# A new order of the work on all five engines of a fused attention and feed-forward kernel

## What was changed

Only the numbers in `AT` and the number of steps change; every instruction, its shape and its engine stay. The diff, cut to some of the kinds of work (the others are renumbered in the same way, mostly with the same neighbours):

```diff
 AT = {
-    "load_weights": (3, 8, 29, 30, 48),
-    "load_inputs": (4, 5, 6, 7),
-    "parts_out": (40, 65, 107),
-    "stacks": (23, 31, 50, 54, 82, 96, 126, 148),
+    "load_weights": (17, 18, 19, 51, 78),
+    "load_inputs": (12, 13, 14, 15),
+    "parts_out": (65, 99, 129),
+    "stacks": (41, 52, 83, 88, 114, 122, 146, 164),
...
-    "first_tiles": (25, 38),
-    "high": (14, 31, 51, 81),
-    "middle": (19, 35, 58, 97),
+    "first_tiles": (41, 61),
+    "high": (34, 51, 82, 112),
+    "middle": (38, 58, 91, 123),
...
-    "ln1_stats": (0, 10, 17, 23),
+    "ln1_stats": (11, 26, 29, 33),
...
-    "gate": (197, 204, 227, 233, 258, 263, 275, 284),
+    "gate": (202, 212, 229, 235, 255, 264, 276, 284),
...
-    "rest": (33, 56, 89),
-    "low": (38, 61, 103),
+    "rest": (56, 87, 118),
+    "low": (62, 95, 127),
...
-    "w_add": (42, 60, 122, 143, 179, 195),
-    "w_round": (40, 56, 58, 87, 114, 141, 142, 160, 169, 193, 194, 223),
+    "w_add": (70, 92, 144, 163, 183, 202),
+    "w_round": (60, 90, 91, 112, 140, 161, 162, 176, 177, 199, 200, 211),
...
-    "w_scaled": (30, 35, 80, 111, 116, 136),
-    "w_subtract": (51, 63, 129, 147, 187, 199),
-    "w_quant": (93, 98, 154, 162, 208, 229),
-    "w_amax": (13, 24, 29, 41, 54, 77),
-    "w_power": (16, 26, 37, 61, 85, 86),
-    "w_inverse": (27, 28, 59, 109, 110, 111),
+    "w_scaled": (51, 64, 132, 136, 145, 156),
+    "w_subtract": (82, 98, 151, 166, 194, 205),
+    "w_quant": (115, 121, 171, 177, 213, 232),
+    "w_amax": (42, 43, 50, 51, 87, 123),
+    "w_power": (46, 47, 79, 80, 103, 126),
+    "w_inverse": (48, 49, 125, 127, 128, 131),
...
-    "inter_inverse": (220, 221, 240, 251, 271, 277, 284, 292),
-    "first_rotation": (8, 9, 14, 15, 19, 20, 22),
+    "inter_inverse": (223, 224, 252, 253, 274, 278, 289, 294),
+    "first_rotation": (23, 30, 31, 36, 39, 40, 41),
...
 }
-STEPS = 298
+STEPS = 311
```

More of the change, by code:

```diff
@@ L72 @@
 AT = {
-    "load_weights": (3, 8, 29, 30, 48),
-    "load_inputs": (4, 5, 6, 7),
-    "parts_out": (40, 65, 107),
-    "stacks": (23, 31, 50, 54, 82, 96, 126, 148),
-    "load_max": (47, 64, 92, 118, 136, 159, 191, 206),
-    "store": (254, 283, 294, 297),
+    "load_weights": (17, 18, 19, 51, 78),
+    "load_inputs": (12, 13, 14, 15),
+    "parts_out": (65, 99, 129),
+    "stacks": (41, 52, 83, 88, 114, 122, 146, 164),
+    "load_max": (76, 97, 119, 137, 157, 174, 196, 210),
+    "store": (255, 281, 295, 310),
@@ L79 @@
     "scores_t": (
[3 rows of a table removed]
[3 rows of a table added]
     ),
     "scores": (
[3 rows of a table removed]
[3 rows of a table added]
     ),
     "pv": (
-        71, 76, 85, 87, 97, 98, 99, 108, 121, 122, 140, 141, 146, 150, 154, 155, 175, 176, 177, 181, 194, 195, 206,
-        207, 211, 212, 222, 228, 236, 240, 241, 243,
-    ),
[L93 to L103, removed]
+        92, 99, 114, 119, 127, 128, 129, 130, 155, 156, 162, 163, 178, 179, 180, 184, 196, 197, 205, 206, 225, 228,
+        234, 235, 239, 240, 246, 252, 263, 264, 265, 267,
+    ),
+    "project_qk": (16, 21, 33, 35, 45, 49, 78, 90),
@@ L104 @@
+    "project_v": (26, 29, 153, 192),
+    "turn_max": (74, 96, 121, 141, 165, 185, 216, 229),
+    "turn_out": (148, 190, 243, 269),
+    "turn_back": (157, 207, 250, 273),
+    "project_out": (174, 222, 255, 274),
+    "turn_xq": (219, 247, 270, 280),
+    "gate_up": (223, 224, 231, 238, 251, 256, 258, 261, 272, 275, 276, 278, 281, 283, 284, 286),
+    "turn_iq": (257, 266, 277, 279, 285, 288, 298, 301),
+    "down": (271, 282, 291, 304),
+    "turn_weights": (132, 145, 201, 212, 262, 268),
     "exp": (
[3 rows of a table removed]
-    ),
@@ L109 @@
-    "evacuate_qk": (8, 9, 22, 24, 33, 34, 64, 70),
-    "first_tiles": (25, 38),
-    "high": (14, 31, 51, 81),
-    "middle": (19, 35, 58, 97),
[L113 to L117, removed]
-    "gate": (197, 204, 227, 233, 258, 263, 275, 284),
-    "evacuate_iq": (235, 243, 266, 270, 285, 286, 294, 296),
@@ L120 @@
-    "evacuate_weights": (107, 121, 175, 186, 239, 245),
[3 rows of a table added]
+    ),
+    "evacuate_qk": (21, 25, 36, 40, 71, 73, 97, 98),
+    "first_tiles": (41, 61),
+    "high": (34, 51, 82, 112),
+    "middle": (38, 58, 91, 123),
+    "evacuate_v": (28, 30, 145, 177),
+    "evacuate_max": (75, 96, 117, 135, 156, 173, 196, 209),
+    "evacuate_o": (118, 126, 159, 170, 200, 213, 232, 244),
+    "evacuate_back": (150, 189, 228, 257),
+    "evacuate_xq": (198, 225, 250, 272),
+    "gate": (202, 212, 229, 235, 255, 264, 276, 284),
@@ L121 @@
+    "evacuate_iq": (234, 243, 262, 267, 286, 289, 299, 302),
+    "evacuate_weights": (128, 141, 184, 192, 239, 247),
     "max": (
[3 rows of a table removed]
[3 rows of a table added]
     ),
     "cut_max": (
-        41, 43, 44, 45, 55, 57, 58, 60, 79, 85, 87, 88, 107, 108, 109, 110, 122, 126, 127, 128, 141, 142, 143, 146,
-        168, 183, 184, 186, 193, 194, 195, 198,
-    ),
-    "ln1_stats": (0, 10, 17, 23),
[L131 to L146, removed]
@@ L147 @@
-    "inter_round": (225, 238, 247, 255, 275, 283, 288, 295),
-    "inner_quantise": (227, 239, 255, 256, 279, 284, 291, 296),
-    "finish": (254, 281, 293, 297),
-    "w_add": (42, 60, 122, 143, 179, 195),
-    "w_round": (40, 56, 58, 87, 114, 141, 142, 160, 169, 193, 194, 223),
-    "w_anchor": (36, 54, 112, 139, 150, 155),
-    "normalise_x": (3, 14, 24, 42),
-    "rest": (33, 56, 89),
-    "low": (38, 61, 103),
-    "normalise_x2": (171, 207, 243, 262),
-    "w_scaled": (30, 35, 80, 111, 116, 136),
@@ L158 @@
-    "w_subtract": (51, 63, 129, 147, 187, 199),
-    "w_quant": (93, 98, 154, 162, 208, 229),
-    "w_amax": (13, 24, 29, 41, 54, 77),
-    "w_power": (16, 26, 37, 61, 85, 86),
-    "w_inverse": (27, 28, 59, 109, 110, 111),
-    "x_power": (177, 212, 246, 264),
-    "x_inverse": (178, 214, 248, 265),
-    "inter_power": (217, 219, 239, 249, 268, 276, 282, 290),
-    "inter_inverse": (220, 221, 240, 251, 271, 277, 284, 292),
-    "first_rotation": (8, 9, 14, 15, 19, 20, 22),
-    "rope": (25, 27, 29, 46, 48, 49, 69, 72, 76),
@@ L169 @@
-    "ln1_rstd": (2, 13, 22, 40),
-    "ln2_rstd": (169, 206, 241, 261),
+        69, 70, 71, 73, 90, 91, 92, 93, 111, 112, 113, 114, 126, 129, 130, 131, 141, 142, 143, 144, 161, 162, 163,
+        164, 186, 187, 190, 193, 200, 201, 202, 203,
+    ),
+    "ln1_stats": (11, 26, 29, 33),
+    "ln1_moments": (12, 27, 34, 35),
+    "ln1_scales": (13, 28, 37, 38),
+    "invert": (143, 179, 225, 249),
+    "divide": (146, 181, 226, 254),
+    "residual": (167, 201, 232, 260),
+    "ln2_stats": (171, 208, 234, 261),
@@ new lines @@
+    "ln2_moments": (175, 209, 235, 262),
+    "ln2_scales": (178, 210, 238, 263),
+    "x_amax": (186, 215, 242, 266),
+    "x_scaled": (188, 219, 244, 269),
+    "x_round": (191, 221, 246, 270),
+    "x_quantise": (192, 222, 247, 272),
+    "silu": (205, 214, 230, 237, 258, 273, 279, 286),
+    "inner": (207, 216, 233, 239, 264, 275, 283, 288),
+    "inter_amax": (212, 220, 236, 245, 265, 276, 284, 290),
+    "inner_scale": (223, 225, 251, 253, 273, 278, 291, 296),
+    "inter_round": (227, 229, 256, 257, 281, 282, 293, 298),
@@ new lines @@
+    "inner_quantise": (229, 236, 257, 260, 282, 285, 297, 299),
+    "finish": (255, 280, 295, 309),
+    "w_add": (70, 92, 144, 163, 183, 202),
+    "w_round": (60, 90, 91, 112, 140, 161, 162, 176, 177, 199, 200, 211),
+    "w_anchor": (56, 76, 137, 147, 165, 175),
+    "normalise_x": (15, 30, 43, 47),
+    "rest": (56, 87, 118),
+    "low": (62, 95, 127),
+    "normalise_x2": (183, 212, 241, 265),
+    "w_scaled": (51, 64, 132, 136, 145, 156),
+    "w_subtract": (82, 98, 151, 166, 194, 205),
@@ new lines @@
+    "w_quant": (115, 121, 171, 177, 213, 232),
+    "w_amax": (42, 43, 50, 51, 87, 123),
+    "w_power": (46, 47, 79, 80, 103, 126),
+    "w_inverse": (48, 49, 125, 127, 128, 131),
+    "x_power": (187, 218, 243, 267),
+    "x_inverse": (188, 219, 244, 268),
+    "inter_power": (217, 222, 250, 251, 271, 277, 287, 292),
+    "inter_inverse": (223, 224, 252, 253, 274, 278, 289, 294),
+    "first_rotation": (23, 30, 31, 36, 39, 40, 41),
+    "rope": (40, 44, 48, 74, 76, 79, 103, 105, 108),
+    "ln1_rstd": (13, 29, 36, 39),
@@ L171 @@
+    "ln2_rstd": (182, 210, 239, 263),
 }
-STEPS = 298
+STEPS = 311
 POOL_X = (0, 1, 2)
```

## The program it belongs to

```python
x = x + xattn(layernorm(x), ctx)      # x, ctx: (64, 64, 256) f32; 8 heads of 8 channels, over 256 positions
x = x + ffn(layernorm(x))             # rows of 256, inner width 1024

def xattn(x, c):
    q, k, v = proj(Wq, bq, x), proj(Wk, bk, c), proj(Wv, bv, c)      # 64 x 64 weights, on channels
    q, k = rope(q, 4), rope(k, 4)
    p = softmax(q @ k.T / sqrt(8))                                   # 256 x 256 for each head and batch
    return proj(Wo, bo, p @ v)

def ffn(x):
    gate, up = mx(x, w_gate), mx(x, w_up)
    return mx(silu(gate) * up, w_down)

def mx(x, w):                          # blocks of 32 share a power of two taken from the block's maximum;
    return q_act(x) @ q_w(w).T         # elements are rounded to a few bits and clipped to 7.5 or 6.0
```

## Baseline

| what | us |
|---|---|
| median of 3 runs | 136.71 (136.55 to 137.09) |
| span of the profiled execution, slowest of 8 cores | 135.3 (cores 132.3 to 135.3) |
| VectorE (DVE) busy | 109.8 (81%) |
| TensorE (PE) busy | 104.1 (77%) |
| GpSimd (POOL) busy | 94.5 (70%) |
| ScalarE (ACT) busy | 81.3 (60%) |

### Profiler output for the unedited kernel

The page is one execution under the profiler, slowest core; times in us unless marked ns, Lnnn a source line. Parts: engine busy times, 40 slices in busy tenths (PEclk is TensorE's granted clock), DMA queues, the critical chain, the costliest instruction groups (busy, mean ns, idle before and its releaser), DMA issues.

```text
span 135.3 us, 2282 instructions; the slowest of 8 cores (132.3 to 135.3 us)
## 1 busy us (share of the span) xinstructions
PE 104.1 (77%) x704; PEld 54.2 (40%) x704; DVE 109.8 (81%) x227; ACT 81.3 (60%) x154; POOL 94.5 (70%) x111
## 2 busy tenths in 40 slices
PE   0088679423689998999989999899999949495652
PEld 0066546111156334346533575443444523152330
DVE  5706997949897899699999898988969967999921
ACT  4023460940086889989979978889799621514120
POOL 7510379886999989999989885999777795155000
PEclk9999999955555999999999999999999995868655
DMA  4799404779474191348330400000000010001001
GB/s 107 154 322 255 140 7 85 185 220 208 97 246 127 27 202 43 95 126 171 62 113 0 116 8 0 0 8 4 0 2 7 0 39 0 0 0 39 12 32 39
DMA packets 13075, 11.16 MB, mean 82 GB/s; under 512 B 1531, under 2 KB 11387, under 8 KB 13063
## 3 DMA queue, kind: packets, MB, share of 16 engines
q1 hardware_dynamic: 12023, 10.61, 30.1%
q10 hardware_dynamic: 1040, 0.40, 1.5%
HBM read 7.21 MB, written 2.88 MB: 75 GB/s over the span
## 4 chain that ended last, share of the span: by engine, by line
PE 43%; DVE 24%; POOL 9%; issue 8%; ACT 7%; DMA 5%; ACTq 3%; DVEq 0%; POOLq 0%
DVE nm L888 10%; PE ps L610 8%; PE ps L594 8%; PE ps L568 7%; PE ps L582 6%; PE ps L670 5%; DMA k_stack<-parts_sb 5%; PE ps L688 3%; DVE q_stack L1049 3%; ACTq L457 2%; ACT probs L740 2%; ACT iq_t L776 2%; DVE w_am L1025 2%; PE ps L639 2%; POOL y L411 2%
## 5 line engine op out<-in xcount | busy, mean ns | idle before, releaser
L888 DVE TENSOR_REDUCE nm<-ps 128x2 f32<-128x512 f32 x64 | 40.9, 683 | 7.0 <-PE ps L568 6.7
L740 ACT ACTIVATE probs<-ps 128x512 f32<-128x512 f32 x64 | 36.1, 598 | 4.4 <-PE ps L582 2.9
L568 PE MATMUL ps<-k_stack,q_stack 96*128 96x256 bf16 x128 | 25.7, 299 | 7.6 <-DMA k_stack<-parts_sb 4.2
L582 PE MATMUL ps<-q_stack,k_stack 99*128 99x512 bf16 x64 | 22.8, 399 | 0.8 <-ACT probs L740 0.7
L568 PEld LDWEIGHTS ps<-k_stack,q_stack 96*128 96x128 bf16 x128 | 10.0, 103 | 22.4 <-DVE nm L888 7.9
L594 PE MATMUL ps<-probs,v_sb 128*32 128x256 f32 x256 | 18.0, 386 | 0.0
L610 PE MATMUL ps<-xn,w_attn_sb 128*128 128x256 f32 x16 | 8.9, 662 | 9.2 <-POOL xn L1129 9.2
L1217 POOL TENSOR_TENSOR w_r<-w_raw,w_anchor 128x1024 bf16<-128x1024 f32 x6 | 12.8, 2125 | 0.0
L1222 POOL TENSOR_TENSOR w_q<-w_r,w_pow 128x1024 bf16<-128x1024 bf16 x6 | 11.4, 1912 | 0.5 <-DVE w_r L1046 0.5
L1208 POOL TENSOR_TENSOR w_raw<-w_raw,w_inv 128x1024 f32<-128x1024 f32 x6 | 11.6, 1941 | 0.0
L803 ACT CAST parts_sb<-qk 128x768 bf16<-128x768 f32 (+1 forms) x8 | 5.8, 775 | 8.2 <-POOL qk L1159 6.9
(11 more groups left out here) (98 smaller groups left out, 215.8 us busy)
## 6 DMA issues: line engine op xcount, KB each, us to landing
parts_scratch<-parts_sb SPq DMA_DIRECT2D x12, 192.0 KB, 3.6
q_stack<-parts_scratch SPq DMA_DIRECT2D x12, 96.0 KB
k_stack<-parts_scratch SPq DMA_DIRECT2D x6, 192.0 KB
w_raw<-in_w_gate SPq DMA_DIRECT2D x2, 512.0 KB, 6.9
w_raw<-in_w_up SPq DMA_DIRECT2D x2, 512.0 KB, 6.7
w_raw<-in_w_down SPq DMA_DIRECT2D x2, 512.0 KB, 6.0
x_in<-in_x SPq DMA_DIRECT2D x4, 128.0 KB, 6.2
c_in<-in_ctx SPq DMA_DIRECT2D x4, 128.0 KB, 5.9
```

The lines of the kernel that those rows point to most:

```text
L568: mm = nc.tensor.matmul(ps[:, S_BANK + hh, qt * T:(qt + 1) * T], q_stack[0:STACK_ROWS, slot, hh, tile, qt * P:(qt + 1) * P], k_stack[0:STA ...
L582: nc.tensor.matmul(ps[:, T_BANK + kt, :], k_stack[0:SHIFT_ROWS, slot, tile, kt * P:(kt + 1) * P], q_stack[0:SHIFT_ROWS, slot, :, tile, :], ...
L740: nc.scalar.activation(probs[:, (n // 4) % 2, (n // 2) % 2, n % 2, :], ps[:, T_BANK + n % 2, :], ACT.Exp, scale=HD ** -0.5).then_inc(s_exp, 1)
L888: nc.vector.tensor_reduce(nm[:, b, NM.index("maximum"), at:at + NQ], ps[:, S_BANK + n % 2, :].rearrange("p (q k) -> p q k", q=NQ), AX.X, A ...
```

## Measured

Change in run time: +1.9%.

The new order is slower: 138.94 us median (138.71 to 140.69, 4 runs) against 136.63 us (136.11 to 137.09, 4 runs) of the kernel before in the same comparison. The ratio is 1.0194, with a 95% interval of 1.0147 to 1.0242. The prediction was 133.0 us, faster. Ratios here leave out executions in which the cores of one die were disturbed and those over 1.5% above the fastest of their kernel, so that a ratio can differ from that of the two medians.

A forecast was written before the change was run, and what follows sets the result against it. Serial chain to about 30 us, then VectorE, TensorE and GpSimd nearly full to about 97, then short chains. Waits saved: 1.2 + 1.0 + 1.5 = 3.7 us, so 136.7 - 3.7 = 133.0 us, between 129.8 and 136.3.

The forecast's parts named there:

- The head: Serial chain up to about 30 us: reordered weight maxima and weight chunk loads were to save 1.2 + 1.0 us.
- the weight maximum that left the first rotation: First rotation on VectorE: putting the four first weight maxima behind it takes about 1.2 us off the chain.
- the weight transfers that left the tiles' way: Between first and second set of tiles: one weight chunk issued there instead of two, put at 1.0 us.
- the head's gain: Savings in the start up to about 30 us, 2.2 us, counted in full at the kernel's end.
- The contention term: Short SBUF-to-SBUF VectorE instructions stretched by long GpSimd ones: 4 to 5 us, a third on the path, 1.5 us gained.
- The named way to the other side: Whole kernel: early gain absorbed and last quantised weight chunk delayed, ending at about 138 us; slower given 0.09.
- an absorbed head: Full middle, 30 to about 97 us: would swallow what the start gains; part of the slower case, chance 0.09.
- a late last weight chunk: Last quantised chunk, awaited by gate and up: moved VectorE conversions delay it some 2 us net; slower case, chance 0.09.

## Afterwards

### Why the prediction was wrong

**The main cause.** The new order puts VectorE's small operations on the weights' inverse scales (w_inv), 0.17 us each when alone, next to long GpSimd instructions at 56 to 60 us, in a stretch where VectorE is full and the row maxima wait behind them. Two of them take 1.23 us together and a third 1.43 us: some 2.2 us of holding up. With all six of these operations given to GpSimd, and VectorE's sequence otherwise as in the new order, the kernel's ratio to the kernel before fell from 1.0194 to 0.9971 (0.9947 to 0.9995): the whole loss. That ratio is of five executions of ten; the median of all ten is 137.18 us against 136.5, most of the loss. This edit also takes the operations' own time off VectorE, 0.7 us for the four in the stretch, and the run doesn't part the two. The other way round, two useless operations of the same form put into the old order, where GpSimd is in the middle of instructions of 1.9 us, took 1.48 and 1.73 us and made it slower by 2.55% (2.23% to 2.87%), 3.5 us. The first of the two filled a wait of VectorE and put no row maximum off beyond the 32nd; the second was paid.

**What the clock adds.** While VectorE is held up, TensorE waits for it, and on seven of the eight cores of the kernel after its granted clock then falls from 1.00 to 0.50 (from 2.4 to 1.2 GHz), between 55.9 and 61.6 us, until 62.0 to 65.0 us; in the kernel before and in the one with these operations on GpSimd no core has such a stretch there. The one core that kept its clock takes 14.7 us from the 33rd to the 49th row maximum, and two more on which, as on it, no w_raw (an addition with two SBUF inputs, 1.16 us when alone and up to 2.82) was long take 15.9 each. With the two useless operations in the old order the four cores whose clock fell take 8.7 to 9.4 us from the 42nd to the 49th maximum, the four others 8.0. By these differences, if nothing else parts the cores, the clock adds 0.7 to 1.4 us to the hold-up on a core where it falls. That the hold-up is what makes it fall is read from these traces and not shown by a run; the four other cores of the kernel with two useless operations had the same hold-up and kept their clock.

**The head: right.** The prediction took 1.2 us for the weight maximum that left the first rotation and 1.0 us for the weight transfers that left the tiles' way. In the traces the last part of the rotation starts at 16.21 us where it started at 17.44, and the 16th row maximum starts 2.0 us earlier (35.3 against 37.3 us, medians over cores). The close agreement of the sum with that is partly luck: the lead is 0.9 us at the first maximum and 4.1 at the 9th, behind the second set of tiles, so that the transfers gave more than 1.0 us there, and it was already shrinking at the 16th.

**That the head's gain reaches the end: wrong.** The prediction added the 2.2 us to the end. By the 17th maximum 0.3 us of the lead is left (1.4 at the 25th). The order of the instructions shows what stands there now: ahead of the scores for the 17th maximum TensorE issues six turned scores and the first eight products with v, where it issued four turned scores. TensorE of the kernel after, its slowest core, on that way:

```profile
35.04 1.06 PE L582 MATMUL ps<-q_stack,k_stack 99*128 99x512 bf16 x2
36.83 1.09 PE L582 MATMUL ps<-q_stack,k_stack 99*128 99x512 bf16 x2 [0.73 <-ACT probs L740]
37.71 1.06 PE L610 MATMUL ps<-xn,w_attn_sb 128*128 128x256 f32 x2
38.57 1.06 PE L610 MATMUL ps<-c_in,w_attn_sb 128*128 128x256 f32 x2
39.56 1.08 PE L594 MATMUL ps<-probs,v_sb 128*32 128x256 f32 x8
40.57 0.87 PE L582 MATMUL ps<-q_stack,k_stack 99*128 99x512 bf16 x2
...
41.54 0.61 PE L568 MATMUL ps<-k_stack,q_stack 96*128 96x256 bf16 x4
```

VectorE waits 2.2 us for the last line. TensorE's clock doesn't explain it: from 36 to 42 us the mean over the cores is 0.77 in the kernel after and 0.61 in the one before. This part was read from the traces and not isolated by a run. Putting the old order back on TensorE and ScalarE whole was no test of it: that kernel took 149.9 us, with the sequences of the other engines left as in the new order, and its 17th maximum came no earlier. Nor does what is left of the lead reach the end: with the small operations on GpSimd the kernel led by 1.0 us at the 49th maximum (69.1 against 70.1) and ended 0.3 us behind (131.2 against 130.9). Where that went wasn't tested.

**The contention term: wrong in its sign.** The prediction saw that small VectorE operations are long when they meet a long GpSimd one, found 4 to 5 us of it in the kernel before, and booked 1.5 us of that as gained. That was the step that failed, the larger of the two. It counted what the old order had and never looked for what the new one would have: nothing in the table of steps says what GpSimd is doing when VectorE reaches an instruction, since the steps of two engines aren't tied. Measured between the 24th and the 48th maximum, the excess rose from 0.56 to 3.92 us. And it grew just where it counts. The long w_pow at 19.6 us in the kernel before stood ahead of the first scores, for which VectorE had to wait anyway (0.83 us idle before its first row maximum); the w_inv at 58.65 us in the kernel after stands between two row maxima. Of the 5.9 us between the 133.0 predicted and the 138.9 measured, 2.2 are the head's gain that didn't arrive, 1.5 the contention that wasn't gained, and the 2.2 left are about what the new hold-ups cost.

**The named way to the other side.** The prediction put slower at about 138 us, by an absorbed head and a late last weight chunk, with a chance of 0.09. The absorbed head came true. The last quantised chunk does end later (103.2 against 99.8 us, medians over the cores), and half of that is there at the 49th maximum already (1.7 us). It isn't the main cause: with w_inv on GpSimd and the chunk in the same place of the order it still ends 1.2 us later than in the kernel before (101.0 us), and the kernel's end is 0.3 us later. Whether it has a part in these 0.3 us isn't shown. That the measured time lies near this 138 is luck.

The Trainium skill has the mechanism ("SBUF — State Buffer", section "SBUF: two separate sides"): VectorE and GpSimd share one pair of SBUF ports, which a VectorE instruction in a 2-port mode and a GpSimd instruction each hold to the end, and "the other fully blocks". This case's traces agree: a clip on VectorE that takes 0.42 us elsewhere starts at 49.13 us, 0.19 us behind the start of a GpSimd multiplication (w_q, 48.94 to 50.85 us), takes 2.00 us and ends 0.28 us behind it, and the amount depends on what is left of GpSimd's instruction, not on the VectorE instruction's own 0.17 or 0.42 us.

### What to carry to other kernels

- A short instruction has two prices: its own time, and the rest of whatever holds the resource it needs. In a full stretch 0.17 us became 1.4 us. Where an order is reworked to avoid collisions, look in the trace of the new order for the minimum and maximum time of each kind of small instruction, on all cores: a gap between them in the busiest stretch is where to look for the loss. It is paid where the engine behind it would have run on, and costs nothing where the engine would have waited anyway. Look at the granted clock of the stretch behind it too.
- Orders planned from positions in a list don't fix who meets whom. What helped here was to put the small instruction on the engine that holds the resource, just ahead of its reader (0.22 us each on GpSimd). Moving it to a spot that looked free in one trace failed here: the clip took 1.49 us at the new place and that kernel 140.5 us.
- When a change renumbers all engines, undo it within one engine and leave every relation between engines as it is. Mixing whole sequences of two orders measured only that they don't fit: with TensorE and ScalarE in the old order and the rest in the new one the kernel took 149.9 us (147.9 at the lowest), and 147.5 (146.9) with VectorE's small operations moved as well.

### What was not expected of the hardware

- Two more VectorE operations of 128x32 cost 3.5 us, ten times their own 0.34 us, in a kernel of 136.5 us, and by the row maxima nearly all of it is the second's.
- A VectorE instruction with two SBUF inputs is long too where a GpSimd instruction began just ahead of it (here a weight scaling, from 62.88 to 64.79 us), on five cores only. In the kernel after, VectorE on core 5:

```profile
63.27 2.60 DVE L405 TENSOR_TENSOR w_raw<-w_raw,w_anchor 128x1024 f32<-128x1024 f32 x1
```

It takes 1.16 us on core 7. The same program on eight cores meets GpSimd differently on each, after small shifts earlier, and the metric takes the worst.
- The block maximum w_am, 128x1024 from SBUF, took 1.20 to 1.22 us every time in all eight traces, also the 118 times that it began with over 0.5 us of a GpSimd instruction still to run. The clip, of as many elements, took 0.42 or 2.00. The Trainium skill ("VectorE: DVE Perf Modes", section "What auto-detection actually checks") says that an instruction takes the mode that reads through both ports where a single source and the destination are in SBUF and their outermost dimensions are both even or equal, if the firmware enables that mode for it. The traces fit if tensor_scalar has it and tensor_reduce hasn't; no run here took it away from one of them.
- TensorE's granted clock in 36 to 45 us was 0.50 on one core and 1.00 on another of the same execution of one kernel (w_inv on GpSimd, the clip moved), with TensorE busy for 8.12 and 7.28 us of the 9. The two cores were 3.1 us apart at the 25th maximum; that the clock was the cause is argued, not shown by a run.
